# Causal mask of the row-maximum blocks: from a TensorE product to a VectorE add-and-maximum per head

## What was changed

In a diagonal block TensorE no longer multiplies the mask in; the four head products start their regions themselves. VectorE takes such a block with four instructions, one per head: each adds the bf16 mask to the 128x128 region in PSUM, takes the maximum along the row into one column of `mpart`, and writes the sum to a new bf16 tile in SBUF that nobody reads. There are two such tiles, and a wait on VectorE's own semaphore stands ahead of reuse. Other blocks keep their single reduction.

```diff
@@ multiply_for_max
-    diagonal = s == base(l)
-    if diagonal:
-        nc.tensor.matmul(bank, K.identb[:], K.maskb[:], start=True, stop=False, skip_group_check=True)
     for h in range(GQ):
         last = nc.tensor.matmul(bank[:, h * P:(h + 1) * P], K.qst[u % 3][0:96, h, l * P:(l + 1) * P],
                                 K.kst[u % 3][0:96, kt * P:(kt + 1) * P],
-                                start=not diagonal, stop=True, skip_group_check=True)
+                                start=True, stop=True)
     last.then_inc(K.m_mm, 1)
@@ greatest_of_block
-    nc.vector.tensor_reduce(K.mpart[:, :, l, s - base(l)], bank.rearrange("p (h c) -> p h c", h=GQ), AX.X, ALU.max)\
-        .then_inc(K.m_red, 1)
+    if s == base(l):
+        n = u * UT + l - 2
+        if n >= 0:
+            dve.wait_ge(K.m_red, n // UT * BB + base(n % UT) + 1)
+        for h in range(GQ):
+            last = nc.vector.tensor_tensor_reduce(K.masked[:, l % 2, h, :], bank[:, h * P:(h + 1) * P], K.maskb[:, 0:P],
+                                                  1.0, MASKED, ALU.add, ALU.max, K.mpart[:, h, l, 0:1])
+        last.then_inc(K.m_red, 1)
+    else:
+        nc.vector.tensor_reduce(K.mpart[:, :, l, s - base(l)], bank.rearrange("p (h c) -> p h c", h=GQ), AX.X, ALU.max)\
+            .then_inc(K.m_red, 1)
@@ build
+            K.masked = sb("masked", [P, 2, GQ, P], BF16)
```

## What the kernel has to compute

```python
x = x + layernorm(attention(layernorm(x)))        # x: 2 x 1024 tokens x 1024
x = x + layernorm(ffn(layernorm(x)))              # 4-bit weights, dequantised in the kernel
# attention: 32 query heads, 8 key heads, head size 32, causal
qg = q.reshape(b, 8, 4, t, 32)
scores = einsum('bhgtd,bhkd->bhgtk', qg, k) / sqrt(32)
scores = where(causal, scores, finfo(float32).min)
attn = softmax(scores, axis=-1)                   # needs each row's maximum over the allowed keys
ctx = einsum('bhgtk,bhkd->bhgtd', attn, v)
```

## Where the time went without the edit

| what | value |
|---|---|
| median of 3 runs | 2387.53 us (2386.7 to 2391.1) |
| profiled execution | 2386.41 us, span 2384.7 us |
| PE busy over the span | 2291.1 us (96%) |
| DVE busy over the span | 1359.2 us (57%) |
| 500 to 550 us, inside attention | PE 48.45, DVE 35.98, ACT 36.44, POOL 15.64 us of 50; granted clock 1.00 |
| L168, DVE, 128x4 <- 128x512 f32 | 528 records, 328.2 us busy, mean 684 ns |
| L153, weight loads of the mask product | 128 of them, from 260.2 to 856.4 us |

### One profiled run, no edit

The page is one execution under the profiler, slowest core; times in us unless marked ns, Lnnn a source line. Parts: engine busy times, 40 slices in busy tenths (PEclk is TensorE's granted clock), DMA queues, the critical chain, the costliest instruction groups (busy, mean ns, idle before and its releaser), DMA issues.

```text
span 2384.7 us, 48136 instructions
## 1 busy us (share of the span) xinstructions
PE 2291.1 (96%) x20344; PEld 1268.2 (53%) x20437; DVE 1359.2 (57%) x2080; ACT 854.6 (36%) x1375; POOL 641.0 (27%) x491
## 2 busy tenths in 40 slices
PE   6899989999999999999999999999999999999998
PEld 4445557777777764444444444444444544444443
DVE  6644466667677643878766666666666678100100
ACT  3311136777777673334333333323333222000000
POOL 2533332223223221342433333323323200100010
PEclk9999989999999999999999999999999999999999
DMA  4323131221221202222333232232321486614110
GB/s 168 138 92 98 42 115 31 54 52 33 55 48 37 55 22 89 80 88 82 78 89 75 59 80 75 67 80 64 78 73 48 121 213 163 214 36 131 36 36 36
DMA packets 117863, 192.51 MB, mean 81 GB/s; under 512 B 15952, under 2 KB 83280, under 8 KB 114736
## 3 DMA queue, kind: packets, MB, share of 16 engines
q1 hardware_dynamic: 117648, 189.42, 28.2%
HBM read 138.81 MB, written 50.05 MB: 79 GB/s over the span
## 4 chain that ended last, share of the span: by engine, by line
PE 47%; DVE 2%; SPq 2%; DMA 1%; issue 1%; ACT 0%; DVEq 0%; ACTq 0%
PE d_ps L1281 32%; PE d_ps L1307 14%; SPq L1175 1%; DVE wos L1631 1%; DVE region L1642 1%; DMA d_zn<-in_down_sz 1%; DMA held<-h_rows 0%; SPq L1159 0%; DVE wos L1621 0%; DVE wos L1619 0%; DVE wos L1636 0%; SPq L1152 0%; DVE d_o_st L1649 0%; DVE region L1813 0%; ACT region L1457 0%
## 5 line engine op out<-in xcount | busy, mean ns | idle before, releaser
L168 DVE TENSOR_REDUCE mpart<-b_m 128x4 f32<-128x512 f32 x528 | 328.2, 684 | 166.1 <-PE b_m L155 166.0
L1281 PE MATMUL d_ps<-region,d_wc 128*128 128x512 f16 (+1 forms) x1848 | 403.0, 381 | 8.2 <-ACT wos L1408 6.5
L1281 PE MATMUL d_ps<-region,held 128*128 128x512 f16 (+1 forms) x1848 | 400.7, 379 | 0.0
L857 ACT ACTIVATE region<-b_st,k_score 128x512 f32<-128x512 f32 x576 | 349.6, 696 | 87.9 <-PE b_st L801 87.1
L1281 PEld LDWEIGHTS d_ps<-region,d_wc 128*128 128x128 f16 (+1 forms) x1848 | 185.1, 100 | 223.8 <-issue 12.2
L1281 PEld LDWEIGHTS d_ps<-region,held 128*128 128x128 f16 (+1 forms) x1848 | 184.9, 100 | 213.9
L820 PE MATMUL b_av<-region,held 128*32 128x128 f32 x4608 | 233.8, 275 | 0.0
L820 PE MATMUL b_av<-region,b_ones 128*32 128x128 f32 x4608 | 231.3, 273 | 0.0
L661 PE MATMUL a_pr<-region 128*128 128x512 f16 x960 | 217.8, 382 | 0.6 <-ACT held L563 0.6
L1649 DVE BATCH_NORM_STATS2 d_o_st<-d_ps 128x6 f32<-128x512 f32 x32 | 20.7, 689 | 318.7 <-PE d_ps L1307 318.7
L1307 PE MATMUL d_ps<-region,wos 128*128 128x512 f16 (+1 forms) x864 | 188.5, 379 | 1.9 <-DMA held<-h_rows 1.9
(11 more groups left out here) (214 smaller groups left out, 2966.3 us busy)
## 6 DMA issues: line engine op xcount, KB each, us to landing
early<-q_rows SPq DMA_DIRECT2D x48, 256.0 KB, 4.5
wos<-in_gu_sz SPq DMA_DIRECT2D x40, 256.0 KB, 6.6
h_rows<-d_xin SPq DMA_DIRECT2D x40, 256.0 KB, 2.6
h_rows<-d_x SPq DMA_DIRECT2D x40, 256.0 KB, 3.0
d_zn<-in_gu_sz SPq DMA_DIRECT2D x36, 256.0 KB, 6.8
early<-in_x SPq DMA_DIRECT2D x16, 512.0 KB, 6.1
q_rows<-wos SPq DMA_DIRECT2D x64, 128.0 KB
d_xin<-in_x SPq DMA_DIRECT2D x16, 512.0 KB, 4.2
```

The costliest lines, as they stand in the source:

```text
L168: nc.vector.tensor_reduce(K.mpart[:, :, l, s - base(l)], bank.rearrange("p (h c) -> p h c", h=GQ), AX.X, ALU.max)\
L857: nc.scalar.activation(p32[:, G % RING, :], ST[G % ST_RING][:], ACT.Exp, scale=K.k_score[:, place_of(u)[1] // 2:place_of(u)[1] // 2 + 1]). ...
L1281: last = nc.tensor.matmul(bank(e, j)[0:w, :], wc[c % 2][:, j, a, k, 0:w], K.X[:, 4 * b:4 * b + 4, FACTOR[j], x, k, :], start=(j in OPENS a ...
```

## A guess before measuring

TensorE was taken to bound attention, VectorE close behind within bursts. Losses of about 3.3 us a unit, 45 to 50 us in all, were cut to +38 us because waits may overlap: 2425 us, range 2392 to 2455.

## Measured

The edit cost 0.64% of the run time.

The changed kernel is slower: 2403.59 us, median of 5 runs (2398.9 to 2407.64), against 2387.53 us before; the ratio is 1.0064 with a 95% interval of 1.0051 to 1.0077. The forecast was 2425 us, range 2392 to 2455. The sign was right; the size, 38 us, is more than double the measured 16 us.

What follows compares the result with a forecast made beforehand.

Steps and rivals of the forecast that it cites:

- some 0.3 us per head, 1.2 us a diagonal block: VectorE's four instructions in a diagonal block: estimated 1.2 us against 0.63 for the single reduction.
- the forecast's 0.63: VectorE's single reduction of a block: three take 1.89 us, 0.63 us each.
- the forecast's own sum: Losses at the diagonal blocks inside attention: about 3.3 us a unit, some 45 to 50 us over the units.
- block 6 costs next to nothing: Diagonal block 6 comes late in its burst and was to cost nothing.
- 0, 1, 10 and 28 cost: Blocks 0 and 1, ahead of the turning of the rows: 1.2 us together; blocks 10 and 28: 0.55 us each.
- The 0.35 us forecast for each of blocks 3, 15 and 21: The burst's sixth block goes at 3.0 us against 2.65 before: 0.35 us lost for each.
- The other side named: Per-head instruction every 0.17 us, diagonal block at most 0.7 us, freed TensorE time shows: about 2380 us; faster 0.12.

## Review

### Why the prediction had the sign right and the size wrong

**What was forecast.** A slowdown of 38 us, to 2425 us; measured were 16 us, 2403.59 us against 2387.53.

**The step that failed: "some 0.3 us per head, 1.2 us a diagonal block".** This price of VectorE's four instructions was worked out from mean durations. On VectorE here the records of neighbouring instructions overlap, and what counts is the distance from start to start. A head's call has a record of 287 ns (so the estimate of its length was good), but the next call starts after 0.213 us, and the accumulator read of 83 ns lies beside it. A diagonal block takes 0.85 us. One reduction takes 0.60 us from start to start, not the forecast's 0.63 (1.89 us divided by three, with the last record's full length in it). So VectorE's extra is 0.25 us a block, not 0.6. The trace of before held the warning: the reductions have a mean length of 684 ns and yet three take 1.89 us; the forecast used the 0.63 us for them and the lengths for the new ones. With 0.85 in place of 1.2 us, and its 0.63 us left, the forecast's own sum gives 0.8 us per unit, 12 us over the 15 units: 2 x 0.22 before the turning of the rows, about nothing for blocks 3, 15 and 21 (1.79 + 0.85 = 2.64 against 2.65 us to the sixth block), 0.2 us each for blocks 10 and 28. Attention grew by 0.89 us per unit and by 12.1 us in all (569.3 to 581.4 us).

**The main cause: VectorE's longer work is paid nearly everywhere, and most of TensorE's freed time turns into waiting for VectorE.** Inside attention the 0.25 us more at each diagonal block costs 1.68 us a unit, and the removed products give back only 0.64 us. TensorE issues six blocks for the maxima in a burst, over three banks, and each waits until VectorE has reduced the block three before it. Six pairs take TensorE alone 2.22 us to the sixth block; in a burst of the changed kernel whose first three blocks hold no diagonal, the sixth block came 2.37 us after the first (503.60 to 505.97), when the reduction of the third had ended (504.02 + 1.89 us). With the mask products taken away alone, and nothing changed on VectorE, the kernel took 2376.28 us: only 12 of the 28 us that the products had taken, while TensorE's waits for VectorE at the blocks doubled from 12.1 to 25.9 us. With the products kept and VectorE's four instructions added, it took 2415.12 us: 27 us more than the 2388.45 us of the kernel before beside it. The change does both, and the second is the larger.

**Where the loss sits was forecast in part.** Made at the diagonal blocks 3, 6, 15 and 21 alone, the change left attention as long as before (568.6 against 569.3 us) and the kernel took 2385.29 us; made at 0, 1, 10 and 28 alone, it lengthened attention by 12.8 us (2397.02 us). That block 6 costs next to nothing, and that 0, 1, 10 and 28 cost, was forecast. The 0.35 us forecast for each of blocks 3, 15 and 21, a third of the forecast's sum, did not come, since the longer VectorE time was overpriced: there the block leads its burst, 0.22 us of product goes ahead of it and 0.25 us of VectorE's time comes behind. At 10 and 28 the product had filled a wait: its removal alone gives back 0.06 us of a burst, and the change costs 0.18 us. At 0 and 1 VectorE's reductions and the combining of the unit's maxima end last in front of the turning of the rows, and the products' removal gives back nothing: TensorE's wait there went from 0.34 to 1.14 us in the unit read, 0.52 us of it the longer chain and 0.28 us because TensorE now arrives earlier.

**The other side named** was a call every 0.17 us and a diagonal block of no more than 0.7 us, 2380 us. The measured 0.213 us lies between that and the forecast. No run tests 0.17 us. An estimate from the two halves measured, 1.68 us a unit for 0.25 us a block against 0.64 us given back, puts a block of 0.7 us (0.1 more than a reduction) at about even, not at a gain.

**Why four small instructions take longer than one.** The Trainium skill ("VectorE: DVE Perf Modes", section on the TRN2 errata) says of operations that read SBUF that a large tile pays SBUF's latency between instructions once and many small tiles pay it each. The scores here are read from PSUM, and the operation differs too, so the trace agrees in kind only: 512 columns as one instruction 0.60 us, as four 0.85 us. How much of the 0.25 us is the split and how much the added mask was not shown; no run splits the plain reduction. The same section's 120 + columns cycles at 0.96 GHz for PSUM to SBUF gives an estimate of 258 ns for 128 columns; the record is 287 ns and the start-to-start distance 213 ns, and the measurement decides.

**What stays open.** The spans of the profiled executions differ by 12.4 us, of which attention is 12.1; the medians differ by 16 us. Most of the rest goes with the granted clock, as a mean over an execution. Of 18 executions of the kernel before, 13 at 0.991 to 0.993 took 2385.89 to 2389.85 us and the five at 0.989 or 0.990 took 2392.47 to 2394.57 us. The changed kernel's one execution at 0.992 took 2398.9 us, and its other four, at 0.986 to 0.989, took 2401.18 to 2407.64 us. So at like clocks the two stand 7 to 13 us apart, around attention's 12, and the median of the changed kernel is that of an execution at 0.989. Which stretch loses the clock, and whether the change has a part in how often it is lower, was not shown. From the last scores product to the end, in identical code, the profiled executions of all the kernels took from 1475.5 to 1481.4 us, and differences of some 5 us in the whole time are not to be read as the change's.

### What to carry to other kernels

Before work is moved from the bounding engine to one with a lower busy share, look at the ring between them: if the bounding engine already waits there now and then, its freed time turns into more waiting, and each added tenth on the other engine is paid in full wherever its chain ends last. Price a string of small instructions by the distance from start to start, taken from rows with several in a row, not by mean durations: here they were 213 and 287 ns, and the size of the loss hung on that. Price the instruction that they replace the same way, 600 ns and not 684. And where an edit repeats at several places of a fixed order, price each place: half of them here cost nothing, the other half everything.

### What was not expected of the hardware

The accumulator read (83 ns) of one call starts together with the next call's add (both at 507.95 us) and adds hardly any distance: a reduction, which has no such read, is followed 85 ns before its recorded end (685 ns long, the next after 600), an add 74 ns before its own (287 ns, the next after 213). Nor does the extra wait of VectorE on its own semaphore leave a gap in the row of calls: they stand 0.213 us apart also from one diagonal block to the next (507.73 to 509.43 us). What writing the bf16 tile to SBUF costs is not shown, as no run leaves it out. Four instructions with an add in place of one 512-column pass over PSUM cost only 0.25 us more.
